# A vision tower on one core: the decay matrix of the first attention from running sums, its group norm on rows of images

## The chip, the core and the metric

The program runs on one core of a Trainium2 chip. The core has a matrix engine (TensorE, "PE" in the rows, with its weight loads as "PEld"), a vector engine (VectorE, "DVE"), an activation engine (ScalarE, "ACT"), a general one (GpSimd, "POOL") and a queue that starts transfers (SyncE, "SP"). Each works through its own list in order; between lists only semaphores order the work. The metric is the device time of one execution in microseconds (us), smaller is better.

## The reference

Sixteen images of 96x96 become 38 tokens each (36 patches, two class tokens) of 256 features, 608 tokens in all. Two layers follow: a decaying linear attention, a gated mixture of value experts, a softmax attention with low-rank ("dora") weights and a routed feed-forward. The change is in the first attention and in the preparation of the dora weights:

```
log_alpha = -softplus(x @ Wa + ba)                 # 16 heads
cum   = cumsum(log_alpha, axis=1)
diff  = cum[:, :, :, None] - cum[:, :, None, :]    # i minus j, within an image
decay = exp(where(causal, diff, -inf))
attn  = einsum(silu(q), silu(k)) * decay
o     = einsum(attn, v)
o     = (o - mean) / sqrt(var + EPS)               # over an image's tokens and a head's 64 features
o     = o * gn_w + gn_b
out   = (o * sigmoid(x @ Wg)) @ Wo
...
Vu = V + Bm @ A                                    # dora: two weights, q and v
W  = m / (norm(Vu) + 1e-8) * Vu
```

## The kernel before

Features lie on the 128 partitions, tokens along the free axis. The tokens are cut into six groups (`GRP`: four of 114, two of 76) that never split an image, so that attention within an image is a masked product within a group. Weights come in 30 pieces; ScalarE copies a piece into a rounded high part (`split`, L1071), GpSimd subtracts to get the low part (`w_lo`, L1721), and TensorE makes each projection of three products (L609 to L611). A projection of a round waits for the low part of its piece.

The first attention runs in rounds c = 0 to 9. In rounds 0 to 7 TensorE projects q and k for two heads, forms the exponent of the decay (three tiles `decay`), applies the output weights of round c-3 (`wo`, into `acc`), multiplies scores and values of round c-1 (`pv0`, L706), forms the scores of this round (`score0`, L716), projects the gate (`g0`, again L609 to L611; its start marks a round in this document), and sums the group-norm statistics of round c-1 (`gn`, L724). Rounds 8 and 9 and a last step finish what is left; `wo` of round 7 ends the stage.

The exponent is a sum over tokens m with j < m <= i of log_alpha. GpSimd builds for each round the products of log_alpha with a triangle (`decay_steps`, L1735, eight instructions, high and low parts), TensorE sums them against a second triangle (L678, two products) and adds the causal mask (L680); ScalarE takes one Exp for a whole tile (L1114, three in a round).

Group norm of a round takes its way round the engines one and two rounds later: VectorE reduces over tokens (L1403, L1405), TensorE sums over a head's 64 partitions, VectorE forms the variance (L1430 to L1434; L1432 is its first product), GpSimd takes the power -1/2 for 128 partitions x 16 images (L1764) and forms scale and shift in four more instructions (L1765 to L1768), VectorE multiplies by the scale (L1395), GpSimd adds the shift (L1756), VectorE multiplies by the gate (L1423), ScalarE rounds the product (L1142), VectorE subtracts to get its low part (L1440), and `wo` may run. In GpSimd's list a round reads: products for the decay of round c+1, shift of round c-2, low parts of the pieces in `SPLITS0[c]`, power of round c-1.

Product tiles go through a ring of four PSUM banks in the order of a table (`psum_order`): a tile may open when the tile four places ahead of it in the table has been read.

The low-rank products (L688) stand before the last `wo`; VectorE adds them (L1448), ScalarE squares them (L1146) before the next norm.

## Time and profile before

| | us |
|---|---|
| runs | 526.69, 529.16, 528.86 (median 528.86) |
| profiled execution | 529.35 |
| span of its trace | 527.5 |
| PE, DVE, ACT, POOL busy | 434.5, 281.3, 198.3, 173.1 |

The span is from the first to the last instruction; 1.85 us lie around it. The first attention takes from about 35 to 188 us of the span. The busy share of an engine is a mean over stages with different limits: the rows below are of the first attention alone. A number in square brackets behind a row is the time that the engine sat idle before it, with what ended the wait.

### The profile page before, as it was taken

What the parts mean: (1) busy time and instruction counts of PE and PEld (TensorE: products, weight loads), DVE (VectorE), ACT (ScalarE), POOL (GpSimd) and SP (SyncE); (2) the same over time, 40 slices, a digit from 0 to 9 for tenths busy, and PEclk for the clock granted to TensorE, in tenths of its full rate; (3) what the DMA queues carried; (4) which work ended last, traced back from release to release, by engine and by line L of the source; (5) the groups of instructions that cost most, each with busy time, mean ns of one, the idle gap of its engine ahead of it and who ended that gap; (6) DMA issues with size and microseconds to landing.
All of it is one profiled execution on the core that took longest, in us unless ns stands there. A gap on an engine that the chain in (4) does not pass through costs nothing.

```text
span 527.5 us, 8709 instructions
## 1 busy us (share of the span) xinstructions
PE 434.5 (82%) x3457; PEld 380.2 (72%) x3457; DVE 281.3 (53%) x509; ACT 198.3 (38%) x418; POOL 173.1 (33%) x172
## 2 busy tenths in 40 slices
PE   4979988987885569999989999996959657539997
PEld 2768887786785458788878878886946445439997
DVE  0254466766666546637775794776742944262111
ACT  0365545244543165842453355253033223303130
POOL 0138898588966603121131331221000210110000
PEclk9969999999988587999999999999797958859996
DMA  9512310100121201011121215111000000003811
GB/s 293 239 49 62 137 42 1 40 21 3 40 60 41 67 12 41 21 42 41 41 60 41 81 41 198 43 41 40 1 0 1 2 2 1 0 1 86 270 46 48
DMA packets 10824, 30.30 MB, mean 57 GB/s; under 512 B 1688, under 2 KB 3992, under 8 KB 10656
## 3 DMA queue, kind: packets, MB, share of 16 engines
q1 hardware_dynamic: 9920, 28.24, 16.8%
q10 hardware_dynamic: 864, 1.50, 0.9%
q8 instruction: 28, 0.46, 0.4%
q14 instruction: 12, 0.10, 0.1%
HBM read 29.11 MB, written 0.62 MB: 56 GB/s over the span
## 4 chain that ended last, share of the span: by engine, by line
PE 61%; DVE 16%; POOL 10%; issue 7%; ACT 4%; DMA 1%; DVEq 0%; ACTq 0%; POOLq 0%
PE ring L609 7%; PE ring L610 6%; PE ring L611 5%; POOL act_hl L1735 4%; PE acc L609 4%; PE acc L610 3%; PE acc L611 3%; PE ring L590 3%; POOL region_x L1764 3%; PE ring L1005 3%; PE ring L994 3%; PE ring L601 3%; PE ring L759 2%; PE ring L1024 2%; DVE region_x L1423 2%
## 5 line engine op out<-in xcount | busy, mean ns | idle before, releaser
L1721 POOL TENSOR_TENSOR w_lo<-raw,w_hi 128x1024 fp32r<-128x1024 f32 (+1 forms) x30 | 70.0, 2337 | 159.5 <-ACT w_hi L1071 159.5
L609 PE MATMUL ring<-hn_hi,w_hi 128*128 128x304 f32 x256 | 84.9, 331 | 17.4 <-DVE region_x L1416 7.4
L610 PE MATMUL ring<-hn_lo,w_hi 128*128 128x304 f32 x256 | 78.5, 307 | 0.0
L611 PE MATMUL ring<-hn_hi,w_lo 128*128 128x304 f32 x256 | 78.2, 306 | 0.0
L609 PEld LDWEIGHTS ring<-hn_hi,w_hi 128*128 128x128 f32 x256 | 49.6, 194 | 28.3 <-DVE region_x L1416 8.7
L609 PE MATMUL acc<-act_hl,w_hi 128*128 128x304 f32 x160 | 52.5, 328 | 11.2 <-DVE act_hl L1440 8.6
L1542 DVE TENSOR_TENSOR act_hl<-region_x 128x1216 fp32r<-128x1216 f32 x32 | 53.2, 1673 | 2.0 <-PE acc L611 1.7
L610 PE MATMUL acc<-act_hl,w_hi 128*128 128x304 f32 x160 | 51.4, 321 | 0.0
L611 PE MATMUL acc<-act_hl,w_lo 128*128 128x304 f32 x160 | 51.0, 319 | 0.0
L610 PEld LDWEIGHTS ring<-hn_lo,w_hi 128*128 128x128 f32 x256 | 49.5, 193 | 0.1
L611 PEld LDWEIGHTS ring<-hn_hi,w_lo 128*128 128x128 f32 x256 | 49.4, 193 | 0.0
L1735 POOL TENSOR_TENSOR act_hl<-region_x,cst 114x456 fp32r<-114x456 f32 (+1 forms) x64 | 44.6, 730 | 6.7 <-PE ring L680 6.7
L1176 ACT ACTIVATE region_x<-ring 128x304 f32<-128x304 f32 x64 | 23.5, 425 | 53.5 <-PE ring L795 36.4
L609 PEld LDWEIGHTS acc<-act_hl,w_hi 128*128 128x128 f32 x160 | 32.7, 205 | 12.4 <-issue 12.3
L1513 DVE COPY_PREDICATED region_x<-region_x,ring 128x304 f32<-128x304 int32 x56 | 27.4, 500 | 17.4 <-PE ring L611 17.3
L1071 ACT ACTIVATE w_hi<-raw 128x1024 fp32r<-128x1024 f32 (+1 forms) x30 | 29.4, 991 | 14.6 <-DMA raw<-in_pieces 8.4
L611 PEld LDWEIGHTS acc<-act_hl,w_lo 128*128 128x128 f32 x160 | 33.0, 206 | 0.0
L610 PEld LDWEIGHTS acc<-act_hl,w_hi 128*128 128x128 f32 x160 | 32.9, 206 | 0.0
L1764 POOL TENSOR_TENSOR region_x<-region_x,minus_half 128x16 f32<-128x16 f32 x8 | 27.5, 3435 | 9.1 <-DVE region_x L1434 9.1
L1784 POOL TENSOR_TENSOR region_x<-region_x 128x320 f32<-128x320 f32 x8 | 5.8, 724 | 62.9 <-DVE region_x L1596 62.9
L1423 DVE SCALAR_TENSOR_TENSOR region_x<-region_x 128x608 f32<-128x608 f32 x8 | 16.8, 2105 | 9.0 <-POOL region_x L1756 9.0
L601 PE MATMUL ring<-region_x 128*128 128x288 f32 x48 | 14.7, 477 | 7.7 <-DMA region_x<-in_patches 7.7
(213 smaller groups left out, 830.7 us busy)
## 6 DMA issues: line engine op xcount, KB each, us to landing
raw<-in_pieces SPq DMA_DIRECT2D x26, 512.0 KB, 3.6
region_x<-in_mlp SPq DMA_DIRECT2D x9, 512.0 KB, 5.1
raw<-in_mlp SPq DMA_DIRECT2D x7, 512.0 KB, 3.6
region_x<-in_patches SPq DMA_DIRECT2D x2, 864.0 KB, 9.0
csb<-in_csb SPq DMA_DIRECT2D x1, 1596.0 KB, 15.3
raw<-in_pieces SPq DMA_DIRECT2D x4, 256.0 KB, 2.7
region_x<-in_wlin ACTq DMA_DIRECT2D x1, 768.0 KB, 4.4
out_t<-region_x SPq DMA_DIRECT2D x4, 152.0 KB, 1.9
```

What stands on the lines that cost most here:

```text
L601: last = mm(p[:, 0:HB * NP], wlin[:, fc, mc * 128:(mc + 1) * 128], patches[:, fc, hf * HB * NP:(hf + 1) * HB * NP], start=(fc == 0), stop= ...
L609: mm(out, w[0][cols_w], x[0][cols_x], start=start, stop=False)
L610: mm(out, w[0][cols_w], x[1][cols_x], start=False, stop=False)
L611: return mm(out, w[1][cols_w], x[0][cols_x], start=False, stop=stop)
L1071: A(w_hi[:, n % SPLIT, 0:width], raw[:, n % RAW, 0:width], ACT.Copy).then_inc(hi_done, 1)
L1176: A(chosen[j % MASKS][:, hf * HT:(hf + 1) * HT], bank("sel", j, hf)[:, 0:HT], ACT.Copy).then_inc(act_evac, 1)
L1423: V.scalar_tensor_tensor(osb[l % 2], tanh_g[l % 3], 1.0, osb[l % 2], ALU.add, ALU.mult).then_inc(gn_gated, 1)
L1513: V.copy_predicated(vt[:, half], chosen[j % MASKS][:, half].bitcast(I32), data).then_inc(dve_evac, 1)
L1542: V.tensor_tensor(act_hl[:, :, o:o + T], gout_hl, chosen[i % MASKS].unsqueeze(1).to_broadcast([128, 2, T]), ALU.mult).then_inc(masked, 1)
L1721: G.tensor_tensor(w_lo[:, n % SPLIT, 0:width], raw[:, n % RAW, 0:width], w_hi[:, n % SPLIT, 0:width].bitcast(F32), ALU.subtract).then_inc( ...
L1735: last = G.tensor_tensor(out, take, upto, ALU.mult)
L1764: settle(G.tensor_tensor(gstd, gvar, minus_half[:, :], ALU.pow))
```

## The change

The decay's exponent becomes cum[i] - cum[j]. In round 0 TensorE sums log_alpha against one triangle twice: turned (`cum_t`, heads on partitions 0 to 15 and again on 32 to 47, tokens along the free axis) and straight (`cum`, tokens on partitions). ScalarE rounds `cum_t`, VectorE puts the low part into rows 32 to 47 and copies the negative of `cum`. In each round a decay tile is then the mask and one product that picks the head's rows out of `cum_t`; cum[j] comes in as the bias of the Exp, one instruction for each group and head, so twelve Exps in a round. GpSimd's `decay_steps` goes.

The group-norm statistics are summed to 16 images on partitions x 2 heads, so the power is taken for 16 x 2 numbers. GpSimd spreads them over 128 columns (`gwide`, two instructions), TensorE turns them back to features x images (`gn_wide`, in its list after k of the next round and ahead of the decay), and VectorE forms scale and shift out of PSUM in two instructions.

The dora products move from behind round 9 to the end of round 8; their squares and sum move into the first pass over the experts, and their four GpSimd instructions behind all pieces.

```diff
+        if c == 0:
+            for hf in halves:
+                add("dve", "cum_t", hf)
+            add("dve", "cum")
+        if c >= 2:
+            add("dve", "gn_wide", c - 2)
+        if c < C0:
             for i in range(3):
                 add("act", "decay", c, i)
...
+        if c == C0:
+            for w in range(2):
+                for kc in range(KC):
+                    add("dve", "dora", w, kc)
...
-                    pe.wait_ge(loaded["csb"], 16)
+                if c == 0:
+                    pe.wait_ge(la_done, 1)
+                    upto = const("neg_upto")
+                    for hf in range(2):
+                        p = open_tile("cum_t", hf)
+                        for gi, (t0, r) in enumerate(GRP):
+                            if t0 // HT == hf:
+                                o = t0 - hf * HT
+                                last = mm(p[0:48, o:o + r], la_twice[0:r, gi, :], upto[0:r, 0:r], start=True, stop=True)
+                        last.then_inc(tiles_filled, 1)
+                    p = open_tile("cum")
...
+                if 2 <= c < C0 + 2:
+                    pe.wait_ge(gwide_done, c - 1)
+                    p = open_tile("gn_wide", c - 2)
+                    for x in range(2):
+                        last = mm(p[:, 16 * x:16 * x + 16], gwide[0:16, x].rearrange("p h n -> p (h n)"), ident[0:16, 0:16],
+                                  start=True, stop=True)
+                    last.then_inc(tiles_filled, 1)
...
+                    halves_t = cum_t[:, :].rearrange("p (f t) -> p f t", f=2)
                     for i in range(3):
                         r = GMAX if i < 2 else 76
                         neg = constb("causal_t" if i < 2 else "causal_t2")
-                        pe.wait_ge(steps_done, 3 * c + i + 1)
                         p = open_tile("decay", c, i)
-                        for x in range(2):
-                            mm(p[0:r, 0:4 * r], after[0:r, 0:r], steps[x][i][0:r, 0:4 * r],
-                               start=(x == 0), stop=False)
-                        mm(p[0:r, 0:4 * r], constb("ident")[0:r, 0:r], neg[0:r, :],
-                           start=False, stop=True).then_inc(tiles_filled, 1)
-                if c == C0 + 2:
-
...
+                        mm(p[0:r, 0:4 * r], constb("ident")[0:r, 0:r], neg[0:r, :], start=True, stop=True)
+                        for hd in (2 * c + i,) if i < 2 else (2 * c, 2 * c + 1):
+                            sel = head_sel[hd // 8][:, hd % 8, 0:r]
+                            if i < 2:
+                                out, tok = p[0:r, 0:4 * r], halves_t[:, :, 0:2 * GMAX]
+                            else:
+                                out, tok = p[0:r, 152 * (hd % 2):152 * (hd % 2) + 152], halves_t[:, :, 2 * GMAX:HT]
+                            last = mm(out.rearrange("p (f t) -> p f t", f=2), sel, tok, start=False, stop=True,
+                                      skip_group_check=True)
+                        last.then_inc(tiles_filled, 1)
...
-                    mm(p[:, 0:32], const("gn_block"), gsum, start=True, stop=True).then_inc(tiles_filled, 1)
+                    for x in range(2):
+                        last = mm(p[0:16, 2 * x:2 * x + 2], gsum[:, 16 * x:16 * x + 16], const("gn_head"),
+                                  start=True, stop=True)
+                    last.then_inc(tiles_filled, 1)
+                if c == C0:
+
+                    pe.wait_ge(loaded["lora"], 16)
+                    for w in range(2):
+                        for kc in range(KC):
+                            p = open_tile("dora", w, kc)
+                            mm(p[:, 0:D], lora[:, (2 * w) * D + kc * 128:(2 * w) * D + (kc + 1) * 128],
+                               lora[:, (2 * w + 1) * D:(2 * w + 2) * D], start=True, stop=True).then_inc(tiles_filled, 1)
...
+                    if c == 0:
+                        for hf in range(2):
+                            act.wait_ge(tiles_filled, filled("cum_t", hf))
+                            A(cum_t[:, hf * HT:(hf + 1) * HT], bank("cum_t", hf)[0:48, 0:HT],
+                              ACT.Copy).then_inc(cum_hi_done, 1)
+                        act.wait_ge(dve_evac, evacuated("cum"))
                     for i in range(3):
                         r = GMAX if i < 2 else 76
                         if c:
                             act.wait_ge(dve_evac, evacuated("score0", c - 1, min(i + 1, 3) if i else 0))
                         act.wait_ge(tiles_filled, filled("decay", c, i))
-                        A(decay[i][0:r, :], bank("decay", c, i)[0:r, 0:4 * r], ACT.Exp).then_inc(act_evac, 1)
+                        for x in range(4):
+                            gi, hd = (x, 2 * c + i) if i < 2 else (4 + x % 2, 2 * c + x // 2)
+                            last = A(decay[i][0:r, x * r:(x + 1) * r], bank("decay", c, i)[0:r, x * r:(x + 1) * r],
+                                     ACT.Exp, bias=cum[0:r, gi, hd:hd + 1])
+                        last.then_inc(act_evac, 1)
...
-            act.wait_ge(dve_evac, evacuated("dora", 1, 1))
-            for w in range(2):
-                for kc in range(KC):
-                    A(junk[:, :], dora_w[w][:, kc, :], ACT.Square,
-                      accum_out=fro[:, 2 * w + kc:2 * w + kc + 1]).then_inc(dora_sq, 1)
-                    act.wait_ge(dora_sq, 2 * w + kc + 1)
...
+                    if c == 0 and e in (1, 3):
+                        for kc in range(KC):
+                            act.wait_ge(dve_evac, evacuated("dora", e // 2, kc))
+                            A(junk[:, :], dora_w[e // 2][:, kc, :], ACT.Square,
+                              accum_out=fro[:, e - 1 + kc:e + kc]).then_inc(dora_sq, 1)
+                            act.wait_ge(dora_sq, e + kc)
...
-                last = V.scalar_tensor_tensor(la[0:r, a:b, :], la[0:r, a:b, :], 0.0, la_ln[0:r, a:b, :],
-                                              ALU.max, ALU.add)
+                for o in (0, 32):
+                    last = V.scalar_tensor_tensor(la_twice[0:r, a:b, o:o + 16], la[0:r, a:b, :], 0.0, la_ln[0:r, a:b, :],
+                                                  ALU.max, ALU.add)
...
+                if c == 0:
+                    for hf in range(2):
+                        dve.wait_ge(cum_hi_done, hf + 1)
+                        low = cum_t[32:48, hf * HT:(hf + 1) * HT]
+                        V.tensor_tensor(low, bank("cum_t", hf)[32:48, 0:HT], low.bitcast(F32),
+                                        ALU.subtract).then_inc(dve_evac, 1)
+                    dve.wait_ge(tiles_filled, filled("cum"))
+                    for r, a, b in both:
+                        last = V.tensor_scalar(cum[0:r, a:b], bank("cum")[0:r, a * 16:b * 16].rearrange(
+                            "p (g n) -> p g n", n=16), -1.0, None, ALU.mult)
+                    last.then_inc(dve_evac, 1)
                 if c >= 2:
                     l = c - 2
-                    dve.wait_ge(gscale_done, l + 1)
+                    dve.wait_ge(tiles_filled, filled("gn_wide", l))
+                    p = bank("gn_wide", l)
+                    V.tensor_scalar(gscale[l % 2], p[:, 0:16], half_w[:, 0, l:l + 1], None, ALU.mult)
+                    V.tensor_scalar(gshift[l % 2], p[:, 16:32], half_w[:, 1, l:l + 1], half_b[:, l:l + 1],
+                                    ALU.mult, ALU.add).then_inc(dve_evac, 1)
+                    dve.wait_ge(dve_evac, evacuated("gn_wide", l))
...
+                    V.tensor_copy(gmean[0:16, :], bank("gn", l)[0:16, 0:4]).then_inc(dve_evac, 1)
                     dve.wait_ge(dve_evac, evacuated("gn", l))
-                    settle(V.tensor_tensor(gvar, gmean[:, 0:16], gmean[:, 0:16], ALU.mult))
-                    settle(V.tensor_tensor(gvar, gmean[:, 16:32], gvar, ALU.subtract))
-                    V.tensor_scalar(gvar, gvar, 0.0, EPS, ALU.max, ALU.add).then_inc(gvar_done, 1)
+                    v = gvar[0:16, :]
+                    settle(V.tensor_tensor(v, gmean[0:16, 0:2], gmean[0:16, 0:2], ALU.mult))
+                    settle(V.tensor_tensor(v, gmean[0:16, 2:4], v, ALU.subtract))
+                    V.tensor_scalar(v, v, 0.0, EPS, ALU.max, ALU.add).then_inc(gvar_done, 1)
...
-            def decay_steps(c):
-
-                if c >= 1:
-                    pool.wait_ge(tiles_filled, filled("decay", c - 1, 2))
-                for i in range(3):
-                    r, g0, n, heads = (GMAX, 0, 4, (2 * c + i,)) if i < 2 else (76, 4, 2, (2 * c, 2 * c + 1))
-                    upto = const("neg_upto")[0:r, 0:r].unsqueeze(1).to_broadcast([r, n, r])
-                    for part, la_part in zip(steps, (la_hi, la_lo)):
-                        for x, hd in enumerate(heads):
-                            out = part[i][0:r, x * n * r:(x + 1) * n * r].rearrange("p (x i) -> p x i", x=n)
-                            take = la_part[0:r, g0:g0 + n, hd].unsqueeze(2).to_broadcast([r, n, r])
-                            last = G.tensor_tensor(out, take, upto, ALU.mult)
-                    last.then_inc(steps_done, 1)
...
-            decay_steps(0)
             split(3)
             split(4)
             for c in range(C0 + 2):
-                if c + 1 < C0:
-                    decay_steps(c + 1)
                 if c >= 2:
                     l = c - 2
-                    pool.wait_ge(gscale_done, l + 1)
                     pool.wait_ge(gn_scaled, l + 1)
...
-                    settle(G.tensor_tensor(gstd, gvar, minus_half[:, :], ALU.pow))
-                    settle(G.tensor_scalar(gscale[l % 2], gstd, col("gn_w", l), 0.5, ALU.mult, ALU.mult))
-                    settle(G.tensor_tensor(gtmp, gmean[:, 0:16], gscale[l % 2], ALU.mult))
-                    settle(G.tensor_scalar(gtmp, gtmp, -1.0, None, ALU.mult))
-                    G.tensor_scalar(gshift[l % 2], gtmp, half_b[:, l:l + 1], None, ALU.add).then_inc(gscale_done, 1)
+                    settle(G.tensor_tensor(gstd[0:16, :], gvar[0:16, :], minus_half[0:16, :], ALU.pow))
+                    if l:
+                        pool.wait_ge(tiles_filled, filled("gn_wide", l - 1))
+                    wide = gstd[0:16, :].unsqueeze(2).to_broadcast([16, 2, 64])
+                    G.tensor_scalar(gwide[0:16, 0], wide, 1.0, None, ALU.mult)
+                    G.tensor_tensor(gwide[0:16, 1], wide, gmean[0:16, 0:2].unsqueeze(2).to_broadcast([16, 2, 64]),
+                                    ALU.mult).then_inc(gwide_done, 1)
             split(14)
+
+            for n in range(15, len(PIECES)):
+                split(n)
...
+    put(f, CST, "gn_head", (i[:, None] // 64 == np.arange(2)[None]) / (64.0 * S))
+    put(f, CST, "head_sel", (i[:48, None] % 32 == np.arange(H0)[None]) * 1.0)
+    put(f, CST, "neg_upto", -1.0 * ((i[:, None] <= i[None]) & (i[:, None] // S == i[None] // S)))
```

The GpSimd list of round 5 reads before (w_lo is the low part of a piece, act_hl the decay products, L1764 the power):

```order
L1735 TENSOR_TENSOR act_hl<-region_x,cst 114x456 x4
L1735 TENSOR_TENSOR act_hl<-region_x,cst 76x152 x4
L1756 TENSOR_TENSOR region_x<-region_x 128x608
L1721 TENSOR_TENSOR w_lo<-raw,w_hi 128x1024
L1764 TENSOR_TENSOR region_x<-region_x,minus_half 128x16
L1765 TENSOR_SCALAR region_x<-region_x,vec 128x16
L1766 TENSOR_TENSOR region_x<-region_x 128x16
L1767 TENSOR_SCALAR region_x<-region_x 128x16
L1768 TENSOR_SCALAR region_x<-region_x,half_b 128x16
```

And after, where L1808 is the shift and L1816 the power:

```order
L1808 TENSOR_TENSOR region_x<-region_x 128x608
L1796 TENSOR_TENSOR w_lo<-raw,w_hi 128x1024
L1816 TENSOR_TENSOR region_x<-region_x,minus_half 16x2
L1820 TENSOR_SCALAR region_x<-region_x 16x128
L1821 TENSOR_TENSOR region_x<-region_x 16x128
```

The eight decay products are gone from the head of the round, and four small instructions behind the power became two wider ones.

TensorE's list between k of round 0 and the gate projection, before:

```order
L678 MATMUL ring<-act_hl,after 114x456 x2
L680 MATMUL ring<-csb 114x456
L678 MATMUL ring<-act_hl,after 114x456 x2
L680 MATMUL ring<-csb 114x456
L678 MATMUL ring<-act_hl,after 76x304 x2
L680 MATMUL ring<-csb 76x304
L716 MATMUL ring<-region_x 114x114 x8
L716 MATMUL ring<-region_x 76x76 x4
```

And after (L689 is `cum_t`, L693 `cum`, L714 the mask, L721 the pick of a head, L750 the scores):

```order
L689 MATMUL ring<-cst,region_x 48x114 x2
L689 MATMUL ring<-cst,region_x 48x76
L689 MATMUL ring<-cst,region_x 48x114 x2
L689 MATMUL ring<-cst,region_x 48x76
L693 MATMUL ring<-region_x,cst 114x16 x4
L693 MATMUL ring<-region_x,cst 76x16 x2
L714 MATMUL ring<-csb 114x456
L721 MATMUL ring<-cum_t,act_hl 114x456
L714 MATMUL ring<-csb 114x456
L721 MATMUL ring<-cum_t,act_hl 114x456
L714 MATMUL ring<-csb 76x304
L721 MATMUL ring<-cum_t,act_hl 76x152 x2
```

Two products of a decay tile became one, and three new tiles stand ahead of the decay.

In a later round the same place of TensorE's list reads after (L700 is `gn_wide`):

```order
L700 MATMUL ring<-cst,region_x 128x16 x2
L714 MATMUL ring<-csb 114x456
L721 MATMUL ring<-cum_t,act_hl 114x456
L714 MATMUL ring<-csb 114x456
L721 MATMUL ring<-cum_t,act_hl 114x456
L714 MATMUL ring<-csb 76x304
L721 MATMUL ring<-cum_t,act_hl 76x152 x2
```

`gn_wide` waits for GpSimd, and the decay, `wo` and everything later of the round stand behind it.

## Rows read from the trace of the kernel before

**Rows 1.** Busy time by stretch: PE, PEld, DVE, ACT, POOL, granted clock, DMA.

```profile
138.00:155.00 17.00, 13.42 (x108) 12.60 (x106) 11.53 (x18) 7.68 (x15) 15.13 (x17) 0.90 0.17 48
```

**Rows 2.** Waits of 108 to 200 us: who waited for whom, total, times, longest.

```profile
PE ring L609 <- POOL w_lo L1721: 6.3, 3, 2.6
```

**Rows 3.** POOL in order of time, rounds 1 and 5: start, us, instruction.

```profile
67.98 2.90 POOL L1764 TENSOR_TENSOR region_x<-region_x,minus_half 128x16 f32<-128x16 f32 x1 [0.53 <-DVE region_x L1434]
...
116.51 3.56 POOL L1764 TENSOR_TENSOR region_x<-region_x,minus_half 128x16 f32<-128x16 f32 x1 [1.46 <-DVE region_x L1434]
...
121.50 5.84 POOL L1735 TENSOR_TENSOR act_hl<-region_x,cst 114x456 fp32r<-114x456 f32 x8
127.31 1.20 POOL L1756 TENSOR_TENSOR region_x<-region_x 128x608 f32<-128x608 f32 x1
128.47 2.33 POOL L1721 TENSOR_TENSOR w_lo<-raw,w_hi 128x1024 fp32r<-128x1024 f32 x1
```

**Rows 4.** PE in order of time, rounds 4 to 7.

```profile
112.00 0.41 PE L609 MATMUL ring<-hn_hi,w_hi 128*128 128x304 f32 x1 [0.95 <-DVE region_x L1416]
...
126.14 0.41 PE L609 MATMUL ring<-hn_hi,w_hi 128*128 128x304 f32 x1 [0.95 <-DVE region_x L1416]
...
127.92 0.30 PE L724 MATMUL ring<-region_x,cst 128*128 128x32 f32 x2
130.86 0.41 PE L609 MATMUL ring<-hn_hi,w_hi 128*128 128x304 f32 x1 [2.64 <-POOL w_lo L1721]
...
159.16 0.41 PE L609 MATMUL ring<-hn_hi,w_hi 128*128 128x304 f32 x1 [0.95 <-DVE region_x L1416]
```

**Rows 5.** DVE in order of time, rounds 5 and 8.

```profile
119.26 0.47 DVE L1389 SCALAR_TENSOR_TENSOR region_x<-region_x,ring 128x304 f32<-128x304 f32 x1 [0.36 <-ACT region_x L1108]
121.58 1.53 DVE L1395 TENSOR_TENSOR region_x<-region_x 128x608 f32<-128x608 f32 x1 [1.84 <-POOL region_x L1768]
...
125.47 1.60 DVE L1416 SCALAR_TENSOR_TENSOR region_x<-ring,region_x 114x456 f32<-114x456 f32 x4
128.54 2.91 DVE L1423 SCALAR_TENSOR_TENSOR region_x<-region_x 128x608 f32<-128x608 f32 x1 [1.47 <-POOL region_x L1756]
...
171.42 1.98 DVE L1432 TENSOR_TENSOR region_x<-region_x 128x16 f32<-128x16 f32 x1
```

**Rows 6.** ACT in order of time: round 5, then the expert stage.

```profile
119.41 1.46 ACT L1114 ACTIVATE region_x<-ring 114x456 f32<-114x456 f32 x3 [0.18 <-PE ring L680]
123.01 0.95 ACT L1121 ACTIVATE region_x<-ring 128x304 f32<-128x304 f32 x2 [2.14 <-PE ring L706]
...
124.62 1.04 ACT L1071 ACTIVATE w_hi<-raw 128x1024 fp32r<-128x1024 f32 x1
...
264.89 1.23 ACT L1184 ACTIVATE region_x<-region_x 114x114 f32<-114x114 f32 x4
```

**Rows 7.** Groups by form, whole span: count, busy us, mean ns.

```profile
L1184 ACT ACTIVATE region_x<-region_x 114x114 f32<-114x114 f32 x32 | 9.8, 384 | 0.0
...
L1790 POOL TENSOR_TENSOR region_x<-region_x,cst 114x128 f32<-114x128 f32 x4 | 1.5, 406 | 29.8 <-DVE region_x L1649 29.8
...
L1772 POOL TENSOR_TENSOR fro<-fro,exponents 128x2 f32<-128x2 f32 x1 | 0.7, 725 | 0.0
```

**Rows 8.** PE in order of time, rounds 0 and 1.

```profile
49.29 0.58 PE L678 MATMUL ring<-act_hl,after 114*114 114x456 f32 x2
...
52.84 0.41 PE L609 MATMUL ring<-hn_hi,w_hi 128*128 128x304 f32 x1
...
63.80 0.41 PE L609 MATMUL ring<-hn_hi,w_hi 128*128 128x304 f32 x1 [0.87 <-DVE region_x L1416]
```

**Rows 9.** PE in order of time, from round 8 to the last `wo`.

```profile
163.50 0.47 PE L609 MATMUL acc<-act_hl,w_hi 128*128 128x304 f32 x1 [2.27 <-DVE act_hl L1440]
...
177.97 3.78 PE L688 MATMUL ring<-region_x 8*128 8x256 f32 x8
184.53 0.59 PE L609 MATMUL acc<-act_hl,w_hi 128*128 128x304 f32 x1 [2.78 <-DVE act_hl L1440]
```

123 lines of the change are left out of this document (60 added, 63 removed).

## The prediction, written before the change was run

> **What bounds the kernel now.** I read the busy times by stretch first, to find a stage in which TensorE is not the one that is full. In the last full round of the first attention it works 13.4 of 17 us and GpSimd 15.1, and the granted clock is 0.90 where it was 1.00 in the rounds before [rows 1]. The waits say whom TensorE waits for at the head of a round: 6.3 us in three waits for the low part of a weight piece from GpSimd [rows 2]. GpSimd's list in time then shows why it is late. It takes the power for 3.56, then four small instructions until 121.5, the decay products for 5.84, the shift for 1.20 and only then the low part for 2.33 [rows 3]: 14.3 us in a row, and with VectorE's variance in between the loop closes on itself. TensorE's rows show the effect: the gate projections of rounds 4 to 7 start at 112.00 and 126.14, and that of round 7 at 159.16; after its 12 products and the group-norm sum at 127.92 TensorE stands 2.64 until q may begin [rows 4]. So here GpSimd sets the period, 47.16 us for three rounds. VectorE suffers too: the scale waits 1.84 for GpSimd, the product with the gate takes 2.91 because it starts while the low part runs (0.65 of it lies behind that part's end at 130.80) [rows 3, 5].
>
> **Rounds 4 to 7, with GpSimd freed.** The change takes from GpSimd eight decay products (5.84) and most of the power. A power of 2 numbers takes 0.72 where one of 16 takes 2.90 undisturbed [rows 3, 7], so 16 partitions x 2 is priced at 0.72. Two instructions 128 wide take 0.4 each (0.406 [rows 7]) where four of 16 were. The low part is then free to start when ScalarE has made the high one, at 125.66 in round 5 [rows 6]: 0.5 before the gate projection. It ends 2.35 later, 1.9 behind the projection's start, and the projection with the new two-part sum takes 2.05 (1.78 from 126.14 to 127.92 [rows 4], 0.27 for the sum and its gaps). So the wait of 2.64 goes. What is late next? The new tile `gn_wide`. The score products end 0.93 behind the start of the gate projection (125.47 + 1.60 against 126.14 [rows 4, 5]). The product with the gate then still meets the low part and ends at 2.8; the variance follows at 3.65. There VectorE starts the low half of the gated product and GpSimd the power, and the two hold each other: a power takes 3.56 in round 5 against 2.90 in round 1, where nothing runs beside it [rows 3], so I add 0.65. Power 0.65 + 0.72, then 0.4 + 0.4 and 0.18 of semaphores: 2.35, so `gn_wide` may run at 6.0. TensorE gets there at 2.05 + 3.4 for q and k (24 products, twice the 12 of the gate) = 5.45. It stands some 0.6, and decay, `wo` and everything of that round stand behind it in its list. From `gn_wide` to the next gate projection I count 7.4: 7.6 now, less 0.2, because a decay tile loses one product of 456 columns and `gn_wide` adds two small ones. A period is 2.05 + 3.4 + 0.6 + 7.4 = 13.45. In front of round 7 two low parts stand (pieces 9 and 10), which hold the variance some 0.85 more: 14.3. Three periods are 41.2 instead of 47.16: **-5.95**. Round 4, with its values and one short wait, gains the shorter decay and that wait: **-0.8**.
>
> **ScalarE's twelve Exps.** Three Exps of a round take 1.46 in a row; twelve take about 12 x 0.28 = 3.4, by the nearest row, four copies of 114 columns with a pointer operand in 1.23, each 0.384 long and begun before the last has ended [rows 6, 7]. The bounds are 1.5 (a quarter of an Exp each) and 4.6 (0.384 each, with no overlap); I take 3.4. In rounds 3 to 7 a `wo` stands between decay and values, and ScalarE is idle for 2.14 there: from 119.41 to 123.01 are 3.60 [rows 6], and 3.4 just fit. The Trainium skill's page "ScalarE: Activation LUTs" (section What ACT_TABLE_LOAD costs) gives an Exp with a bias pointer 280 ns and 0.833 ns a column, and lets neighbours overlap by 93 ns. That would make the twelve 3.26, an estimate from that page, and the sum 0.3 us smaller over the two rounds that have no such cover; the row has its operand as a scale and from SBUF, so no row here shows the bias itself.
>
> **Rounds 0 to 3.** There is no cover in the first rounds. Round 0 first: k ends at 49.3 and the gate projection starts at 52.84 [rows 8]. Now `cum_t` needs six products and `cum` six. The first half is there about 0.8 behind k: three 4-byte products of 114 columns at 0.2 each (a dora product of 256 takes 0.95 [rows 9] at the lower clock, so some 0.21 for 114 at the upper), and the way to ScalarE. Two ScalarE copies take 0.95 [rows 6], VectorE's last subtraction 0.5 (a 304-wide VectorE product takes 0.47 [rows 5]), its two copies of `cum` 0.4: 51.95. Then 3.5 for the Exps, with the last score tile behind them since the ring has four banks, so the gate projection starts at about 55.9: **+3.05** (bounds: +1.3 with Exps at 1.5 and nothing else changed, +4.3 with Exps at 4.6). Round 1 (its gate projection starts at 63.80 now [rows 8]): the Exps are 1.95 longer, and of this some 0.75 falls on time in which ScalarE would have waited for values; +1.2. Round 2: the same cost, but VectorE's scale no longer waits for GpSimd; +0.5. Round 3: the late VectorE of that round is in time; -1.2. Together **+0.5**.
>
> **The tail.** In round 7 the gate projection starts 3.2 earlier, at about 155.95. Before, `wo` of round 5 started 4.34 behind it, at 163.50 [rows 4, 9], held only by the low half. Now `gn_wide` stands ahead of it in the list: variance at 3.65, GpSimd 2.35, `gn_wide` itself with its start 0.7: 6.7, **+2.35**. From there to the last `wo` were 21.03 us (163.50 to 184.53 [rows 9]). Now: `wo` and values at the lower clock 4.8, as TensorE stood still before them, copies and reductions 2.05, gate 0.8, the low part of piece 12 holds the variance 2.4 (its first product takes 1.98 there now [rows 5], for the same reason), variance 0.6, GpSimd 2.35, `gn_wide` 0.45, scale and shift 2.4, gate 0.8, and 2.75 for the rounding, which ScalarE does behind the high part of piece 13, and VectorE's low half: 19.4, **-1.65**. The dora products (3.78 [rows 9]) fall into TensorE's wait for the last `gn_wide`, and VectorE's four additions into VectorE's; nothing. Uncovered they would cost up to 3.8. The four squares on ScalarE meet an expert pass in which TensorE sets the pace: 0 to 0.5, I take 0. GpSimd's four dora instructions wait behind pieces that are done long before anybody needs them: 0. The smaller constants load beside the patches: 0 (a gain at most).
>
> **Sum.** 3.05 + 0.5 - 0.8 - 5.95 + 2.35 - 1.65 = -2.5 us. The profiled execution took 529.35 (a span of 527.5 and 1.85 around it), so it becomes 526.85; it lies 0.5 above the median of the runs, 528.86, from which the same step gives **526.4**. That is -0.47%. About 0.5%, 2.6 us, is what a measurement of this kernel can tell from no change; the bounds are 526.2 and 531.5.
>
> **Rivals.**
> A. *The group norm arrives in time* (faster). If the power does not wait for VectorE's low half and the two wide instructions cost 0.22, GpSimd's part is 1.3 and not 2.35. For it: GpSimd is idle at that point and the power is the only thing in its way; in round 8 a power of the old kind started first. Against it: 3.56 against 2.90 [rows 3]. Two waits of 0.6 go, the one of 1.45 falls to 0.4, and the tail has two such chains: -1.2 - 1.05 - 2.1 = -4.35, that is **522.0**.
> B. *`gn_wide` holds TensorE* (slower). The place is TensorE's list between k and decay in rounds 5 to 9; everything queues behind it. If the two wide instructions cost 1.0 each (a spread operand, a form that no row has), the part of GpSimd is 3.6 and each of five chains 1.25 longer: +6.25, **532.6**. It decides from 2.85 on, where the gain is used up. For it: the forecast already has TensorE waiting there, so each tenth counts five times. Against it: 128 numbers in 0.406 [rows 7].
> C. *ScalarE becomes the bound* (slower). Exps at 4.6 instead of 3.4 end 1.0 behind the time at which the values are ready, in five rounds, and cost 1.2 in three: +8.6, **535.0**. Against it: four in 1.23.
> D. *The change does not free TensorE.* If the low part were not held by GpSimd's list but by ScalarE's high part, the waits of [rows 2] would stay: +5.3 at most, with the rest as forecast **531.7**. Against it: the high part is done at 125.66 and the low part starts at 128.47 [rows 3, 6].
>
> **Chances.** Forecast 0.42 (its own range 524.5 to 528.5, with not quite half of it under 526.2), A 0.32, B 0.17, C 0.06, D 0.03. Faster by over 0.5%: 0.32 + 0.17 = 0.49. Slower: most of B, C and D, 0.21. Within: 0.30. The range reaches to both neighbours, 520.0 to 532.5, which leaves out C and the far ends of A and B; the unknown prices (Exps, wide instructions, first sums) make it that wide.
>
> **What would show it.** In the profile after: no L1735; periods of the gate projection near 13.5 in rounds 4 to 7 and no wait of TensorE for the low part over 0.5; a wait of TensorE ahead of `gn_wide` of about 0.6 in the middle rounds and several us in round 8; Exps starting every 0.28; the first gate projection near 55.9; granted clock 1.00 until round 7. Wrong would be: `gn_wide` never waited for (A), waits over 1.5 in each round (B), values' copies following the last Exp without a gap in rounds 3 to 7 (C).

## The result and the profile after

The changed kernel takes 539.35 us (median of four runs, 537.76 to 541.25) where the kernel before takes 529.01: a ratio of 1.0188, 95% interval 1.0114 to 1.0261. On another chip it was 542.56 against 528.58, 1.0252 (1.0220 to 1.0285). Forecast were 526.4 and a range up to 532.5. The prediction was wrong in sign. (Ratios leave out executions over 1.5% above the fastest of their kernel; medians and means below take all.)

The profiled execution took 538.62, its span is 536.8, 9.3 more than before. TensorE's rows, in order of time, give the starts that answer to [rows 4, 8, 9] (a start, a duration, the instruction, in brackets the idle time ahead of it and who ended it):

```profile
55.32 0.41 PE L620 MATMUL ring<-hn_hi,w_hi 128*128 128x304 f32 x1
...
67.25 0.41 PE L620 MATMUL ring<-hn_hi,w_hi 128*128 128x304 f32 x1 [1.40 <-DVE region_x L1489]
...
95.88 0.41 PE L620 MATMUL ring<-hn_hi,w_hi 128*128 128x304 f32 x1 [0.95 <-DVE region_x L1489]
...
118.40 0.41 PE L620 MATMUL ring<-hn_hi,w_hi 128*128 128x304 f32 x1 [0.95 <-DVE region_x L1489]
...
123.97 0.61 PE L700 MATMUL ring<-cst,region_x 16*128 16x16 f32 x4
...
126.51 0.41 PE L620 MATMUL acc<-act_hl,w_hi 128*128 128x304 f32 x1
...
129.44 1.97 PE L740 MATMUL ring<-region_x 114*64 114x114 f32 x24
...
134.11 0.41 PE L620 MATMUL ring<-hn_hi,w_hi 128*128 128x304 f32 x1 [0.95 <-DVE region_x L1489]
...
139.69 0.61 PE L700 MATMUL ring<-cst,region_x 16*128 16x16 f32 x4
140.23 0.40 PE L714 MATMUL ring<-csb 114*114 114x456 bf16 x1
...
142.22 0.41 PE L620 MATMUL acc<-act_hl,w_hi 128*128 128x304 f32 x1
...
144.07 1.52 PE L740 MATMUL ring<-region_x 114*64 114x114 f32 x24
...
148.29 0.41 PE L620 MATMUL ring<-hn_hi,w_hi 128*128 128x304 f32 x1 [0.95 <-DVE region_x L1489]
...
154.78 0.61 PE L700 MATMUL ring<-cst,region_x 16*128 16x16 f32 x4 [0.85 <-POOL region_x L1821]
...
164.92 0.41 PE L620 MATMUL ring<-hn_hi,w_hi 128*128 128x304 f32 x1 [0.95 <-DVE region_x L1489]
...
169.99 0.61 PE L700 MATMUL ring<-cst,region_x 16*128 16x16 f32 x4 [2.96 <-POOL region_x L1821]
170.53 0.41 PE L620 MATMUL acc<-act_hl,w_hi 128*128 128x304 f32 x1
...
183.16 1.03 PE L700 MATMUL ring<-cst,region_x 16*128 16x16 f32 x4 [1.98 <-POOL region_x L1821]
...
190.39 0.59 PE L620 MATMUL acc<-act_hl,w_hi 128*128 128x304 f32 x1 [2.86 <-DVE act_hl L1514]
...
208.99 0.60 PE L620 MATMUL ring<-hn_hi,w_hi 128*128 128x304 f32 x1
```

The wait for the low part is gone, as forecast: 6.3 us in three waits before [rows 2], no such row now. `gn_wide` (L700) is waited for not at all in the middle rounds, 0.85 in round 7, 2.96 and 1.98 behind it. And still three periods, 118.40 to 164.92, take 46.52, against 47.16 [rows 4]; 41.2 were forecast. The round from 134.11 to 148.29 has no stall but the old 0.95 and takes 14.18: from `gn_wide` to the next gate projection it is 8.60 (139.69 to 148.29) where I counted 7.4. The round before it takes 15.71, the one behind it 16.63.

Busy time by stretch shows what is different in those two (columns as in [rows 1]; the seventh number from the left, behind POOL's, is the granted clock). Three pairs: `gn_wide` and decay, then what follows:

```profile
72.80:75.40 2.60, 2.60 (x13) 1.48 (x12) 1.90 (x5) 1.56 (x6) 0.23 (x1) 1.00 0.00 0
75.40:82.20 6.80, 6.80 (x54) 6.50 (x54) 3.61 (x7) 3.20 (x11) 0.98 (x1) 0.53 0.01 2
123.90:126.60 2.70, 2.70 (x14) 1.53 (x12) 1.95 (x5) 1.61 (x6) 0.28 (x1) 1.00 0.00 0
126.60:130.10 3.50, 3.50 (x17) 3.20 (x19) 0.00 (x0) 1.70 (x8) 0.93 (x1) 0.56 0.02 5
154.70:157.30 2.60, 2.52 (x11) 1.43 (x11) 1.49 (x4) 1.08 (x5) 0.55 (x2) 1.00 0.01 2
157.30:160.80 3.50, 3.50 (x18) 3.18 (x17) 0.00 (x0) 1.81 (x9) 0.69 (x1) 0.56 0.00 0
```

In rounds 2, 5 and 7 the granted clock falls to about half, the lower of its two levels (1.2 instead of 2.4 GHz), at the end of the stretch of `gn_wide` (four products of 16 columns over 16 rows), masks (bf16) and head picks (products over 48 rows). In this document such a drop is a fall, and such a stretch is thin, next to the products over 128 rows and 304 columns around it. In rounds 2 and 5 TensorE is busy there all the time by the profile, 2.60 of 2.60 and 2.70 of 2.70 us; in round 7 its wait of 0.85 stands just ahead of the stretch. The products behind the fall then take longer: the values' 24 products 1.97 us in round 5 against 1.52 in round 6, the `wo` ahead of them 2.93 (126.51 to 129.44) against 1.85 (142.22 to 144.07).

GpSimd is what the forecast made of it, or better. In order of time, round 4 and the power of round 7 (answers to [rows 3]):

```profile
117.99 2.39 POOL L1796 TENSOR_TENSOR w_lo<-raw,w_hi 128x1024 fp32r<-128x1024 f32 x1 [4.64 <-ACT w_hi L1115]
121.73 0.72 POOL L1816 TENSOR_TENSOR region_x<-region_x,minus_half 16x2 f32<-16x2 f32 x1 [1.35 <-DVE region_x L1508]
122.54 0.53 POOL L1820 TENSOR_SCALAR region_x<-region_x 16x128 f32<-16x128 f32 x1
123.04 0.39 POOL L1821 TENSOR_TENSOR region_x<-region_x 16x128 f32<-16x128 f32 x1
...
152.54 1.21 POOL L1816 TENSOR_TENSOR region_x<-region_x,minus_half 16x2 f32<-16x2 f32 x1 [0.47 <-DVE region_x L1508]
```

The low part starts 0.4 ahead of the gate projection at 118.40, the power takes 0.72, and the last number is there at 123.43, just ahead of TensorE. VectorE's low half of the gated product, in its order of time in the same two rounds:

```profile
121.81 0.79 DVE L1514 TENSOR_TENSOR act_hl<-region_x,act_hl 128x608 fp32r<-128x608 f32 x1 [0.16 <-ACT act_hl L1195]
...
152.38 0.79 DVE L1514 TENSOR_TENSOR act_hl<-region_x,act_hl 128x608 fp32r<-128x608 f32 x1
```

In round 4 the power starts 0.08 ahead of the low half and takes 0.72; in round 7 the low half is ahead by 0.16 and the power takes 1.21. ScalarE's twelve Exps, in its order of time (answers to the three of 1.46 in [rows 6]):

```profile
125.41 2.89 ACT L1165 ACTIVATE region_x<-ring,region_x 114x114 f32<-114x114 f32 x12 [0.84 <-DVE region_x L1464]
```

2.89, one every 0.24, against 3.4 forecast. The estimate from the figures of the Trainium skill's page "ScalarE: Activation LUTs" (section What ACT_TABLE_LOAD costs) was 3.26; the measurement is shorter than both.

### The profile page after: what moved, and what is told of

Its sections match the earlier page's. It is cut to its first block and busy times, and to the rows that moved or that the text cites. A ratio compares the mean times of both kernels' runs of the same rounds, so it can differ in the third digit from the quotient of the medians.

```text
span 536.8 us, 8826 instructions
## 1 busy us (share of the span) xinstructions
PE 451.9 (84%) x3513; PEld 388.6 (72%) x3513; DVE 276.3 (51%) x533; ACT 211.5 (39%) x491; POOL 108.5 (20%) x91
## 5 line engine op out<-in xcount | busy, mean ns | idle before, releaser
L620 PE MATMUL acc<-act_hl,w_hi 128*128 128x304 f32 x160 | 53.3, 333 | 5.7 <-DVE act_hl L1514 2.9
L621 PE MATMUL acc<-act_hl,w_hi 128*128 128x304 f32 x160 | 52.0, 325 | 0.0
L1610 DVE TENSOR_TENSOR act_hl<-region_x 128x1216 fp32r<-128x1216 f32 x32 | 50.2, 1579 | 1.9 <-PE acc L622 1.6
L1223 ACT ACTIVATE region_x<-ring 128x304 f32<-128x304 f32 x64 | 23.4, 423 | 51.6 <-PE ring L835 34.3
L620 PEld LDWEIGHTS acc<-act_hl,w_hi 128*128 128x128 f32 x160 | 33.2, 207 | 6.7 <-POOL w_lo L1796 3.2
L621 PEld LDWEIGHTS acc<-act_hl,w_hi 128*128 128x128 f32 x160 | 33.5, 210 | 0.0
L1165 ACT ACTIVATE region_x<-ring,region_x 114x114 f32<-114x114 f32 (+1 forms) x96 | 23.1, 364 | 8.1 <-PE ring L721 5.5
L1476 DVE TENSOR_REDUCE region_x<-region_x 128x16 f32<-128x608 f32 x8 | 6.3, 786 | 35.6 <-ACT region_x L1174 35.6
L1097 ACT ACTIVATE region_x<-region_x 128x608 f32<-128x608 f32 x8 | 5.7, 710 | 46.7 <-DVE region_x L1350 46.7
L1151 ACT ACTIVATE region_x<-ring 128x304 f32<-128x304 f32 x32 | 13.5, 422 | 21.6 <-PE ring L622 21.2
```

Of the source, the lines that this page charges most:

```text
L620: mm(out, w[0][cols_w], x[0][cols_x], start=start, stop=False)
L621: mm(out, w[0][cols_w], x[1][cols_x], start=False, stop=False)
L1165: last = A(decay[i][0:r, x * r:(x + 1) * r], bank("decay", c, i)[0:r, x * r:(x + 1) * r], ACT.Exp, bias=cum[0:r, gi, hd:hd + 1])
L1223: A(chosen[j % MASKS][:, hf * HT:(hf + 1) * HT], bank("sel", j, hf)[:, 0:HT], ACT.Copy).then_inc(act_evac, 1)
L1610: V.tensor_tensor(act_hl[:, :, o:o + T], gout_hl, chosen[i % MASKS].unsqueeze(1).to_broadcast([128, 2, T]), ALU.mult).then_inc(masked, 1)
```

## Experiments

Theory 1, the clock: `gn_wide` and the new decay stand in a row on TensorE, a thin stretch of 2.5 us in each of rounds 2 to 7, and behind it the granted clock falls; most of the loss is that. Theory 2: TensorE's own added instructions (0.54 for `gn_wide`, 0.47 more for decay, six plus six first sums) and the waits for `gn_wide`. Theory 3: the luck of one profile. All executions have a mean granted clock; with two levels, twice what it lacks to 1, times the span, is the time spent at the lower one. Half of that time is the most that it can cost. It is summed over the whole program, not over the rounds alone. "Before" was run on the same chip each time. The edits are shown in short form, against the changed kernel unless another is named.

| | executions | median us | before, median | ratio (95%) | at the lower clock, mean us | before |
|---|---|---|---|---|---|---|
| changed kernel | 4 | 539.35 | 529.01 | 1.0188 (1.0114 to 1.0261) | 116 | |
| e5 changed kernel | 7 | 542.56 | 528.58 | 1.0252 (1.0220 to 1.0285) | 120 | 100 |
| e1 no new norm | 12 | 528.50 | 529.42 | 0.9937 (0.9907 to 0.9967) | 103 | 103 |
| e2 no new decay | 12 | 530.31 | 529.42 | 1.0019 (0.9999 to 1.0040) | 97 | 103 |
| e3 `gn_wide` later | 12 | 531.05 | 529.42 | 0.9998 (0.9967 to 1.0030) | 102 | 103 |
| e4 three Exps | 6 | 534.36 | 529.42 | 1.0111 (1.0082 to 1.0141) | 111 | 103 |
| e6 dense between | 8 | 534.89 | 528.58 | 1.0089 (1.0048 to 1.0130) | 98 | 100 |
| e7 thin alone | 6 | 539.47 | 528.58 | 1.0186 (1.0149 to 1.0222) | 116 | 100 |
| e8 both norms | 12 | 531.44 | 528.58 | 1.0041 (1.0009 to 1.0072) | 110 | 100 |
| e9 thin and dense | 6 | 537.32 | 529.09 | 1.0137 (1.0097 to 1.0177) | 107 | 101 |
| e10 low part later | 12 | 526.88 | 529.09 | 0.9949 (0.9922 to 0.9977) | 104 | 101 |

Longer executions of one kernel have more time at the lower clock: e5's shortest, 534.85, has 108 us of it and its longest, 544.12, has 127. Not all of this is in the rounds. From the first projection of the experts on, which starts at 208.99 in the first profile, all kernels of the table run the same instructions, and their profiles take from 322.78 us there (e11, granted clock 0.92) to 329.92 (e12, 0.89). A few us between two kernels can therefore arise behind the change, and no run separates how much of a difference between medians does.

**e1: the group norm as before.**

```diff
-    gn_wide: four products on TensorE, power on 16x2, two wide GpSimd instructions
+    power on 128x16 and four small GpSimd instructions; scale and shift from them
```

> The changed kernel with its group norm put back (power on 128x16, four small GpSimd instructions, no gn_wide on TensorE); new decay and moved dora stay. Theory 1, the clock: the falls of the granted clock in rounds 1 to 7 come from TensorE's thin stretch at the round's head (gn_wide 0.54 and decay 1.99 in a row); with the stretch a fifth shorter they get rarer: at most one in rounds 1 to 7 and 530 to 534 us. Theory 2, TensorE's own added instructions: 0.54 less in each of eight rounds, falls as often as before, 535 us. Theory 3, the luck of one profile: 537 to 541.

528.50: 11 to 14 under the changed kernel, and under the 530 to 534 of theory 1. Its rounds, TensorE in order of time:

```profile
131.54 0.41 PE L617 MATMUL ring<-hn_hi,w_hi 128*128 128x304 f32 x1 [0.95 <-DVE region_x L1469]
...
137.03 0.36 PE L704 MATMUL ring<-csb 114*114 114x456 bf16 x1
...
138.97 0.41 PE L617 MATMUL acc<-act_hl,w_hi 128*128 128x304 f32 x1
...
145.05 0.41 PE L617 MATMUL ring<-hn_hi,w_hi 128*128 128x304 f32 x1 [0.95 <-DVE region_x L1469]
```

13.51 a round (13.49, 13.51, 13.51 from round 4 to 7), no fall there (two begin near the gate projections of rounds 0 and 1), no wait for a low part: three periods are 40.5 against 47.16. The forecast's largest term, GpSimd freed of the decay products, is right, and needs no new group norm: its power of 3.5 and low part fit into a round without `decay_steps`. The whole gain is still small: the gate projection of round 3 starts at 96.39 where it started at 89.93 before.

**e2: the decay as before.**

```diff
-    decay tile = mask + head picks out of cum_t; twelve Exps with bias
+    decay_steps on GpSimd; decay tile = two dense products + mask; three Exps
```

> The changed kernel with the old decay (eight products on GpSimd, dense products on TensorE, three Exps); the new group norm with gn_wide and the moved dora stay. Theory 1, the clock: decay is dense again, gn_wide alone is too short to lower the clock: no more falls in rounds 1 to 7 than the kernel before has, 526 to 529 us, since GpSimd is 2.5 us a round shorter than before and TensorE 0.54 longer. Theory 2, added instructions: round 0 gives back 2.5, rounds 1 to 7 give back 0.47 each, GpSimd takes back up to 1 a round: 532 to 535. If GpSimd's products bind again, a wait of TensorE for a low part of over 1 us shows in rounds 4 to 7.

530.31. With `gn_wide` in its place but dense products behind it the time at the lower clock is 97 us, less than before's 103. So `gn_wide` alone has no fall behind it in e2's profile, and the new decay alone none from round 2 on in e1's; falls stand there only where the two are in a row. GpSimd binds again, but less, a wait of 1.00 where 2.64 was [rows 4]:

```profile
125.66 0.41 PE L616 MATMUL ring<-hn_hi,w_hi 128*128 128x304 f32 x1 [0.95 <-DVE region_x L1441]
...
128.77 0.41 PE L616 MATMUL ring<-hn_hi,w_hi 128*128 128x304 f32 x1 [1.00 <-POOL w_lo L1747]
...
132.30 0.61 PE L682 MATMUL ring<-cst,region_x 16*128 16x16 f32 x4
132.85 0.67 PE L694 MATMUL ring<-act_hl,after 114*114 114x456 f32 x2
...
134.46 0.41 PE L616 MATMUL acc<-act_hl,w_hi 128*128 128x304 f32 x1
...
140.54 0.41 PE L616 MATMUL ring<-hn_hi,w_hi 128*128 128x304 f32 x1 [0.95 <-DVE region_x L1441]
```

The median lies between the two theories' numbers (526 to 529, 532 to 535).

**e3: `gn_wide` behind `wo`.**

```diff
-                gn_wide(c)      # rounds 2 to 8, ahead of decay
                 decay(c)
                 wo(c - 3)
+                gn_wide(c)      # ahead of the values
                 values(c - 1)
```

> The changed kernel with gn_wide behind the output projection (before the values) in rounds 2 to 8 instead of ahead of decay; round 9 as it was. The thin stretch is cut in two, with the dense products of wo between from round 3 on. Theory 1, the clock: at most one fall in rounds 3 to 7; with the waits for gn_wide of 0.85 (round 7) and 2.96 (round 8) gone, 531 to 534 us. Theory 2, added instructions and waits: the waits alone go, 535.5 to 537.

531.05: by a move of four tiny products alone, 8 to 12 us under the changed kernel, and 102 us at the lower clock instead of 116 to 120. The waits for `gn_wide` that went were 0.85 and 2.96. A round has the same instructions and is even from round 4 on:

```profile
134.28 0.41 PE L622 MATMUL ring<-hn_hi,w_hi 128*128 128x304 f32 x1 [0.95 <-DVE region_x L1496]
...
139.76 0.36 PE L719 MATMUL ring<-csb 114*114 114x456 bf16 x1
...
143.56 0.61 PE L702 MATMUL ring<-cst,region_x 16*128 16x16 f32 x4
144.10 1.52 PE L747 MATMUL ring<-region_x 114*64 114x114 f32 x24
...
148.32 0.41 PE L622 MATMUL ring<-hn_hi,w_hi 128*128 128x304 f32 x1 [0.95 <-DVE region_x L1496]
```

The profiles of the changed kernel (538.62) and of e3 (530.75) lie near their medians and show where the 7.9 between them are. Up to round 4's gate projection e3 is 1.8 longer (120.22 against 118.40), with falls that begin near the gate projections of rounds 0 and 1. It gains 4.4 in rounds 5 to 7 (42.15 against 46.52), 3.1 from there to the experts (40.98 against 44.07) and 2.3 behind that (325.55 against 327.81).

**e4 and e14: three Exps.**

```diff
-                        for x in range(4): Exp(decay[i], 114 columns, bias=cum[:, gi, hd])
+                        Exp(decay[i], 456 columns)
```

> The changed kernel with three Exps a round over whole tiles, without the key side's bias (the decay's second factor is left out of the result). It prices the nine more Exps. Theory 1 and 2 alike: ScalarE has 2.1 us and more to spare in rounds 3 to 7, so only rounds 0 to 2 gain, 1.4 in round 0 and 0.5 in each of the next two: 537 us, with falls of the clock as often as before. Rival, ScalarE holds the loop: 0.7 to 1.4 a round, 530 to 533 us.

> A further profile of e4 (three Exps, the key side's factor left out), whose 534.36 lay 3 us under what both theories gave. If the Exps cost TensorE time at the upper clock, rounds without a fall are shorter than the changed kernel's 14.2; if only the clock differs, they are 14.2 again and the falls are fewer.

534.36, less than both theories gave and near the rival's 530 to 533. These kernels leave out the key side's factor. But in rounds 3 to 7 the periods without a fall are 14.17 to 14.19, as with twelve (14.18), so the Exps hold nothing there; what is less is the falls: one in rounds 2 to 7 (period 16.62) in both profiles, where the changed kernel's three profiles have three each, and 111 us at the lower clock instead of 116 to 120. Why fewer falls follow from other work of ScalarE is not settled.

**e5 and e11: the changed kernel again.**

> The changed kernel itself, on one chip with the three that follow: 537 to 541 us in the median. Theory 1, the clock: in its profile the granted clock falls at least twice within rounds 1 to 7, each time with gn_wide and decay just behind TensorE, and the periods with a fall are 15.5 to 16.7 where those without are 14.2. Theory 3, the luck of one profile: no falls in rounds 1 to 7 and 532 to 534 us.

> A further profile of the changed kernel, since the clock's falls stand elsewhere in each execution. Theory 1, the clock: two to four falls in rounds 1 to 7, each behind gn_wide and decay, and the executions that are longer have more of them. Theory 2, added instructions: falls at random places, not behind gn_wide.

e5's median is 542.56, over the 537 to 541 expected, its profiled execution the shortest of seven at 534.85, with periods of 15.15 into round 3, 15.72 into round 5 and 16.64 into round 7: falls where the first profile has them (the one of round 2 reaches into the period behind it). e11 (533.46) has them in rounds 3, 4 and 7; its stretches around the one of round 4, `gn_wide` at 110.57 in the first:

```profile
109.00:113.10 4.10, 4.10 (x24) 2.83 (x22) 2.71 (x7) 2.38 (x8) 0.19 (x1) 1.00 0.01 4
113.10:116.50 3.40, 3.40 (x16) 3.10 (x17) 0.00 (x0) 1.80 (x8) 1.02 (x1) 0.57 0.00 0
```

The round changes from execution to execution, the place within rounds 2 to 7 does not: of 18 such stretches in three profiles nine have a fall behind them. e11 shows one more place: its period from round 0 to 1 is 14.17 where the first profile has 11.93, with a fall behind the first sums, decay and scores of round 0. Of the 14 profiles with the new decay ten have this fall (periods of 13.2 to 14.2), four have not (11.9); with the old decay the period is 10.95 (e2) and 10.96 [rows 8]. Theory 3 falls.

**e6: more work at that place.**

```diff
                         p = open_tile("decay", c, i)
+                        if c >= 2 and i == 0:
+                            for _ in range(4):      # overwritten by the mask
+                                mm(p[:, 0:HT], hn_hi[:, 0, 0:128], hn_hi[:, 1, 0:HT])
                         mm(p[0:r, 0:4 * r], constb("ident")[0:r, 0:r], neg[0:r, :])
```

> The changed kernel with four dense products of 304 columns, whose result is overwritten, between gn_wide and the masks in rounds 2 to 7: TensorE does 0.5 us more in each of six rounds. Theory 1, the clock: the stretch is no longer thin, the falls of rounds 2 to 7 go, and the kernel does more and gets faster: 534 to 537 us. Theory 2, added instructions: 3 us slower than the changed kernel, 542 us. The sign tells them apart.

534.89, 7.7 under e5 on the same chip, with more instructions. TensorE in order of time:

```profile
142.99 0.61 PE L700 MATMUL ring<-cst,region_x 16*128 16x16 f32 x4
143.53 0.82 PE L716 MATMUL ring<-hn_hi 128*128 128x304 f32 x4
...
152.21 0.41 PE L620 MATMUL ring<-hn_hi,w_hi 128*128 128x304 f32 x1 [0.95 <-DVE region_x L1492]
```

The periods into rounds 5 and 6 are 14.79 and 14.80, 0.6 longer than the changed kernel's 14.18, as built, and none of rounds 3 to 7 has a fall; the time at the lower clock is 98 us instead of 120. Theory 2 (542) falls. Where the 7.7 us lie is not shown: e6's profiled execution (538.24) is longer than its median and reaches the experts at 213.43, later than the changed kernel's three (206.66 to 208.99).

**e7, e12 and e9: thin products that wait for nothing.** On e1's kernel:

```diff
                         p = open_tile("decay", c, i)
+                        if c >= 2 and i == 0:
+                            for x in range(2):      # overwritten by the mask
+                                mm(p[:, 16 * x:16 * x + 16], const("ones")[0:16, :], ident[0:16, 0:16])
+                            # e9: here the four dense products of e6 as well
```

> The kernel of e1 (old group norm, new decay) with four tiny products of 16 columns, which wait for nothing and whose result is overwritten, ahead of the masks in rounds 2 to 7: what gn_wide does to TensorE without what it waits for. Theory 1, the clock: falls come back in rounds 2 to 7: 6 x 0.54 and about three falls of 1.5 us, 535 to 537 us. Theory 2, added instructions: 6 x 0.54 = 3.2 alone, of which the wait of 0.95 ahead of the gate projection gives nothing back: 531.7. Theory 4, it was gn_wide's waits: 528.5 to 529.

> A further profile of e7 (old group norm, tiny products ahead of the masks). Its first profile had one fall in round 0 and none in rounds 2 to 7, at 535.75 us, where its median is 539.47. Theory 1: an execution near the median has one to three falls in rounds 2 to 7, behind the tiny products and the masks. Theory 2: no falls there, and the 11 us over e1 stand elsewhere, in rows that are longer at the upper clock.

> The kernel of e7 (old group norm, tiny products that wait for nothing ahead of the masks) with four dense products of 304 columns between the tiny ones and the masks in rounds 2 to 7, 0.6 us a round more. Theory 1, the clock: as in e6, more work and a shorter time: 534 to 536.5 us, under the 539.5 of e7. Theory 2, added instructions: 539.5 + 3.6 = 543. Rival, the dense products helped in e6 only because they stood between gn_wide and what waits for it: not under 539.5.

e7: 539.47, 11 us over e1, from four tiny products in each of six rounds, which wait for nothing; `gn_wide`'s waits are not needed for the loss. At the upper clock they cost 0.67 a round (14.16 to 14.18 against 13.51), 4.0 in all. The other 7 are about the most that 13 us more at the lower clock (116 against 103) can cost. Where they lie is not shown: both profiles caught short executions (535.75, 536.21), and neither has a fall in rounds 2 to 7, behind the same thin stretch. There the expectations of e7 and e12 missed. Of the 5.8 by which e7's profile is longer than e1's, 3.4 lie behind the first projection of the experts. e9 does 0.6 a round more than e7 and is 2 us shorter, 537.32; over the 536.5 forecast and with intervals that overlap (1.0097 to 1.0177, 1.0149 to 1.0222). It excludes the 543 of theory 2, no more.

**e13: e1 again.**

> A further profile of e1 (new decay, old group norm). Theory 1: no falls in rounds 3 to 7, periods of 13.5 again, at most one or two in rounds 0 to 2, where no wo stands between decay and values. Theory 2: as many falls as in e11.

522.89, with one fall in the rounds, at round 2's gate projection (a period of 14.89 to the next, where e1 has 13.34), and 13.48 to 13.50 a round from round 4 on.

**e8 and e10: better versions.** e8 is e1 with the new norm for the last two head pairs; e10 is e1 with one list of GpSimd in another order:

```diff
-                for n in SPLITS0[c]:            # 8: (12,), 9: (13,)
+                if c == C0 + 1:
+                    pool.wait_ge(og_lo_done, C0)
+                for n in SPLITS0[c] if c < C0 else (12, 13) if c > C0 else ():
                     split(n)
```

> The best of the parts together: the kernel of e1 (new decay, moved dora, old group norm) with the new group norm for the last two head pairs alone, where TensorE waits anyway; gn_wide of round 8 behind wo. Theory 1: rounds stay at 13.5 with no falls in 3 to 7; the chain from the last sum to the last wo falls from 14.4 to 12.8: 526 to 527.5 us, 0.5% under the kernel before. Rival: the tail's gain is lost to the clock, which stays at its lower level there: 528.5.

> The kernel of e1 (new decay, moved dora, old group norm) with GpSimd's low part of piece 12 moved from round 8 behind the end of round 9, so that it no longer runs beside VectorE's product with the gate (2.91 in e1's round 8 and 1.83 in round 9, where 0.78 stands alone). The chain from the last group-norm sum to the last wo falls by 2.1 and 1.0: 525 to 526 us, 0.6 to 0.8% under the kernel before. Rival: the three low parts then run beside the norm and hold VectorE there as long: 528.5.

e8: the chain from the last sum to the last `wo` is 12.80 as forecast, but 7.46 instead of 6.38 pass between `wo` of round 8 and that sum, so 0.55 is left; the kernel has 110 us at the lower clock (e1 103) and is not better. The rival had the direction, not the size (528.5 against 531.44). e10: VectorE's product with the gate in round 8, the first row of e1, the second of e10, each in VectorE's order of time:

```profile
169.22 2.91 DVE L1476 SCALAR_TENSOR_TENSOR region_x<-region_x 128x608 f32<-128x608 f32 x1
```

```profile
167.64 0.78 DVE L1476 SCALAR_TENSOR_TENSOR region_x<-region_x 128x608 f32<-128x608 f32 x1
```

It no longer runs beside a low part; the chain from the last sum to the last `wo` is 11.18 instead of 14.43, as forecast. The kernel takes 526.88, 0.9949 of before (0.9922 to 0.9977); 525 to 526 were expected. With e1 it is one of two versions here that are faster than before by their intervals and medians. That it is faster than e1 (0.9937, 0.9907 to 0.9967) is not shown.

## Why the prediction was wrong

| term | forecast | profiled execution |
|---|---|---|
| round 0 | +3.05 | +2.48 |
| rounds 1 to 4 | +0.5 - 0.8 | +3.92 |
| rounds 5 to 7 | -5.95 | -0.64 |
| to `wo` of round 5's pair | +2.35 | +1.27 |
| to the last `wo` | -1.65 | -1.17 |
| behind it | 0 | +3.44 |
| sum | -2.5 | +9.3 |

(Starts of the gate projections 55.32, 118.40 and 164.92 and of `wo` 170.53 and 190.39, less those of before [rows 4, 8, 9]; behind it 536.8 - 190.39 against 527.5 - 184.53.)

The step that failed first: "From `gn_wide` to the next gate projection I count 7.4: 7.6 now, less 0.2, because a decay tile loses one product of 456 columns and `gn_wide` adds two small ones." It is 8.60. `gn_wide` is two instructions in the list but four products in the trace, and takes 0.54 (139.69 to 140.23); decay became longer, not shorter: 1.99 (140.23 to 142.22), where it took 1.52 before. Two rows more of before, in TensorE's order of time, the first product of a decay and the `wo` behind it:

```profile
134.30 0.58 PE L678 MATMUL ring<-act_hl,after 114*114 114x456 f32 x2
...
135.82 0.41 PE L609 MATMUL acc<-act_hl,w_hi 128*128 128x304 f32 x1
```

e1 and e2 show the two prices apart (1.94 from mask to `wo`; 0.55 from `gn_wide` to the old decay, and that 1.61). I priced `gn_wide` as small because its columns are few, and gave decay the loss of one product without a row for a product over 48 rows. At 1.2 a round in six rounds that is 7, more than the 5.95 forecast for rounds 5 to 7.

The second: "granted clock 1.00 until round 7" stood only among the signs, and no term or rival had another clock in rounds 1 to 6. The profile shows three falls: 1.5 in round 5 and 1.6 in round 7 (15.71, and 16.63 less the 0.85 of waiting, against 14.18), and 2.1 in rounds 2 and 3: 28.6 from 67.25 to the gate projection of round 3, where e7, with as many products, takes 26.6. Behind the last `wo` there are 2.1 more up to the first projection of the experts (190.39 to 208.99, before 184.53 to 201.02), where the sums of the norm ran at the lower clock; 1.3 lie behind that. Together this is 7.3 of the 11.8 between forecast and profile. In rounds 5 to 7 the falls weigh more than the first step: 3.1 of the 5.3 that are missing there, against 2.2 in three rounds of 14.18 where 13.45 stood (the first step, less the wait of 0.6 that did not come). The profiles of e1, e3 and e6 have no fall in rounds 3 to 7, so the falls there belong to the order of the products; e7's two profiles have the thin stretch and no fall, so the stretch does not always bring one. In other executions round 0 has one more (e11). By mean clocks 13 to 20 us more are spent at the lower level, so at most 7 to 10 of the 10 to 14 us; that the clock is most of the loss in the medians too is argued from this, not shown place by place.

What was right: GpSimd set the period and the change freed it (e1: -6.65 in three periods, -5.95 forecast; rival D is out). Round 0 costs about what was summed. The Exps hide behind `wo` (rival C is out, e4). Rival A had the mechanism: `gn_wide`'s numbers are there in time in the middle rounds, since the power does not wait for VectorE's low half where it starts first (0.72 in round 4, 0.08 ahead). Where the low half is first, something like the forecast's added 0.65 is there: 0.5, a power of 1.21 in rounds 7 and 8 (152.54 and 180.92, each 0.16 behind), and TensorE waits 0.85 in round 7. The same order goes with the old powers: 3.56 at 116.51, with the low half at 116.48, and 2.94 in e1 where the power started 0.01 ahead (86.06). The 2.90 of round 1 was not alone either: two VectorE products of 128x304 ran beside it (69.00 and 69.83), but no low half. What rival A said for itself, that a power of the old kind started first in round 8, is not in the trace of before: there the low half starts at 173.73 and the power at 173.90. Rival B had the sign and the place, TensorE's list between k and decay, and the wrong mechanism: in the middle rounds TensorE does not wait for GpSimd there, it is at work.

## What to carry to other kernels

Work that is taken from a helper engine and given to TensorE as a few small products is not free there: count its rows one behind the other, and ask what stands next to it. A stretch of products of few columns or few rows can be followed by a lower clock for the dense ones behind it, though TensorE never stands in it (which of the two matters here was not tried); try another order, with dense products between, before you give up the change, and compare mean clocks over many executions, not one profile. And when a change has two halves, run each alone: here the gain needed one half alone, and the two together made the loss.
